# Two of eight key tiles of the attention turned by the DMA queue instead of TensorE

**Trace summary.** How to read it: one execution, slowest core, us unless ns; L and a number is a source line. 1 busy time by engine, 2 the same in 40 slices (tenths; PEclk the granted TensorE clock), 3 DMA queues, 4 the chain that set the end, 5 groups by cost and what they waited for, 6 DMA issues and landing times.

```text
span 207.7 us, 4189 instructions; the slowest of 8 cores (203.4 to 207.7 us)
## 1 busy us (share of the span) xinstructions
PE 195.3 (94%) x1582; PEld 150.3 (72%) x1582; DVE 140.9 (68%) x290; ACT 149.7 (72%) x278; POOL 61.0 (29%) x111
## 2 busy tenths in 40 slices
PE   8769999999997999999999999999999999999980
PEld 8546798866764767777677777767886767799970
DVE  0103977598978798889796776979678661261683
ACT  2204688897995999989997699999779893111462
POOL 1154548648400073031121001410910043512000
PEclk9969999999999999999999999999999999999998
DMA  4975899998899300000000000000199700000032
GB/s 93 265 135 138 199 206 144 257 260 224 164 222 254 147 0 0 3 0 3 0 0 3 2 2 3 0 0 3 30 287 228 266 0 3 3 0 0 2 104 101
DMA packets 9219, 19.47 MB, mean 94 GB/s; under 512 B 2192, under 2 KB 3664, under 8 KB 9072
## 3 DMA queue, kind: packets, MB, share of 16 engines
q0 software_dynamic: 3968, 10.16, 22.3%
q1 hardware_dynamic: 4368, 8.13, 13.9%
q10 hardware_dynamic: 864, 0.92, 1.9%
HBM read 12.52 MB, written 1.05 MB: 65 GB/s over the span
## 4 chain that ended last, share of the span: by engine, by line
PE 54%; SPq 13%; ACT 10%; DVE 9%; DMA 9%; issue 2%; ACTq 1%; DVEq 0%
PE bank L876 17%; PE pv L864 11%; PE scores L889 9%; PE bank L795 7%; SPq L286 6%; SPq L297 6%; ACT ring L516 5%; DMA xT_sb<-xT_dram 5%; DMA q_stack<-w_sb 4%; PE scores L898 4%; DVE ring L643 3%; PE bank L775 3%; PE bank L748 2%; ACT probsT L501 2%; ACT probsT L505 1%
## 5 line engine op out<-in xcount | busy, mean ns | idle before, releaser
L643 DVE CUSTOM_DVE_ANT_0 ring<-scores,mask 128x1024 f32<-128x1024 f32 x64 | 77.2, 1212 | 2.9 <-PE scores L889 2.6
L876 PE MATMUL bank<-ident,ring 128*128 128x128 f32 x512 | 77.5, 277 | 1.2 <-DVE probsT L667 0.7
L516 ACT ACTIVATE ring<-ring,low 128x1024 f32<-128x1024 f32 x64 | 73.8, 1153 | 5.4 <-DVE low L643 5.4
L876 PEld LDWEIGHTS bank<-ident,ring 128*128 128x128 f32 x512 | 59.6, 140 | 21.9 <-issue 12.7
L889 PE MATMUL scores<-k_stack,q_stack 128*128 128x512 f32 x128 | 59.0, 475 | 0.5 <-DVE low L643 0.5
L501 ACT ACTIVATE probsT<-bank 128x512 f32<-128x512 f32 x64 | 38.2, 597 | 8.8 <-PE bank L876 7.0
L667 DVE COPY probsT<-bank 128x512 f32<-128x512 f32 x42 | 28.9, 689 | 11.5 <-PE bank L876 11.2
L864 PE MATMUL pv<-probsT,v_rows 128*32 128x256 f32 x512 | 34.1, 385 | 0.1
L889 PEld LDWEIGHTS scores<-k_stack,q_stack 128*128 128x128 f32 x128 | 23.7, 190 | 1.5 <-DVE low L643 1.0
L381 POOL TENSOR_TENSOR guard<-sums,recip 128x8 f32<-128x8 f32 x8 | 1.6, 205 | 77.3 <-DVE recip L676 77.3
L864 PEld LDWEIGHTS pv<-probsT,v_rows 128*32 128x32 f32 x512 | 13.7, 109 | 13.3 <-issue 7.3
(11 more groups left out here) (93 smaller groups left out, 221.5 us busy)
## 6 DMA issues: line engine op xcount, KB each, us to landing
q_stack<-adjT_dram POOLq DMA_DIRECT2D x4, 512.0 KB, 7.8
k_stack<-adjT_dram POOLq DMA_DIRECT2D x4, 512.0 KB, 14.2
mask<-adj_dram POOLq DMA_DIRECT2D x6, 256.0 KB, 8.1
k_stack<-k_parts SPq DMA_DIRECT2D x8, 128.0 KB, 4.3
k_stack<-k_parts POOLq DMA_DIRECT2D x8, 128.0 KB, 4.3
rows<-x_dram SPq DMA_DIRECT2D x1, 1024.0 KB, 13.6
xT_sb<-xT_dram SPq DMA_DIRECT2D x3, 256.0 KB, 6.3
q_stack<-parts POOLq DMA_DIRECT2D x8, 96.0 KB, 4.4
```

The costliest lines, as they stand in the source:

```text
L516: act.activation(ring[:, e % RING, :], ring[:, e % RING, :], ACT.Exp, bias=low[:, e:e + 1], scale=-1.0, accum_out=sums[:, e // OCT % 2, e ...
L643: nc.vector.tensor_tensor_reduce(ring[:, e % RING, :], scores[:, e % 2, :], mask[:, query_tile(e), :], -SCALE, 3e38, ALU.add, ALU.min, low ...
L876: mm = nc.tensor.transpose(banks[bank][:, c * P:(c + 1) * P], ring[:, t % RING, k * P:(k + 1) * P], ident[:, :])
```

**Old kernel.**

| | us |
|---|---|
| median of 3 runs (lowest, highest) | 212.53 (211.21, 213.19) |
| the profiled execution | 209.72 |
| its span on the slowest core | 207.7 |
| lowest and highest span of the 8 cores | 203.4 to 207.7 |
| TensorE busy (share of the span) | 195.3 (94%) |
| ScalarE busy | 149.7 (72%) |
| VectorE busy | 140.9 (68%) |
| GpSimd (POOL) busy | 61.0 (29%) |

**Reference program.**

```python
def reference(x, adj, Wq, bq, Wk, bk, Wv, bv, Wo, bo, W, b):   # x (8, 1024, 256) f32, adj (1024, 1024) int32
    def attention(h):                                          # 8 heads of 32
        q, k, v = (split_heads(h @ M.T + m) for M, m in ((Wq, bq), (Wk, bk), (Wv, bv)))
        scores = jnp.einsum('bhqd,bhkd->bhqk', q, k) * (1.0 / np.sqrt(32))
        scores = jnp.where((adj == 0)[None, None, :, :], -jnp.inf, scores)
        out = jnp.einsum('bhqk,bhkd->bhqd', jax.nn.softmax(scores, axis=-1), v)
        return out.transpose(0, 2, 1, 3).reshape(b, n, 256) @ Wo.T + bo
    def messages(x):
        Wi, Wj = W[:, :256], W[:, 256:]
        mi, mj = jnp.einsum('bkd,od->bko', x, Wi), jnp.einsum('bkd,od->bko', x, Wj)
        a = adj.astype(x.dtype)
        return a.sum(axis=1)[None, :, None] * (mi + b) + jnp.einsum('ij,bjo->bio', a, mj)
    x = _layernorm(x + attention(x), axis=-1)
    return _layernorm(x + messages(x), axis=-1)
```

**Modification.** In units 16 to 55 TensorE turns six of the eight key tiles, three to a bank. The other two are turned by a transposing DMA of the SP queue, which takes the 256 single-precision columns as 512 half words. That puts the low and the high halves of a number in neighbouring partitions; two copies a unit bring every second partition together, and POOL interleaves the halves, a pair of units at a time, into the place of the turned tiles. The rows of the values for these two tiles are put in the same order of keys by eight small DMAs. VectorE waits for the DMA's read before it writes a ring slot again. Apart from this, loads of the opening are issued in another order and from other queues, eight warm-up matmuls are added, POOL's small steps are placed by unit, and in the second norm VectorE takes the next group's sum between two steps of a group; the sixth tile's norm goes to POOL.

```diff
...
-WARM_UPS = 52
+WARM_UPS = 60
 RING = 4
 LAG = 3
 PV_STEP = LAG + OCT
 PV_BATCH = 2
+XBAR_FROM, XBAR_END = 16, 56
+PE_TILES = NT - 2
+CROSSED, PAIRED, BEHIND = 8, 4, 4
+EDGE_STEP, JOIN_STEP, EDGES_STEP = 9, 9, 58
 BANKS = 3
...
+        v_last = [wv_sb[:, g, :].rearrange("p (k n) -> p k n", n=P) for g in range(G)]
+        crossed = [xT_sb[:, i // 2, i % 2, 0:QUARTER].bitcast(U16).rearrange("p (k n) -> p k n", n=P) for i in range(CROSSED)]
+        paired = [k_parts1[:, i // 2, i % 2 * HALF:(i % 2 + 1) * HALF].bitcast(U16).rearrange("p (b u k n) -> p b u k n", b=2, u=2, k=2) for i in range(PAIRED)]
+        def half_tiles(t, half):
+            n = (PE_TILES if XBAR_FROM <= t < XBAR_END else NT) // 2
+            return range(half * n, (half + 1) * n)
         def turned_place(t, half):
-            o, unit, keys = t // OCT, t % OCT, slice(half * NT // 2, (half + 1) * NT // 2)
+            tiles = half_tiles(t, half)
+            o, unit, keys = t // OCT, t % OCT, slice(tiles[0], tiles[-1] + 1)
             return probsT[:, unit, keys, :] if o % 2 == 0 else probsT[:, keys, unit, :]
+        def turned_tiles(bank, t):
+            return banks[bank][:, 0:len(half_tiles(t, 0)) * P].rearrange("p (k n) -> p k n", n=P)
+        def crossed_place(t):
+            o, unit = t // OCT, t % OCT
+            tiles = probsT[:, unit:unit + 2, PE_TILES:NT, :] if o % 2 == 0 else probsT[:, PE_TILES:NT, unit:unit + 2, :]
+            return tiles.bitcast(U16)
...
+            sp.wait_ge(xT_in[3], 16)
             load(wv_sb[:, :, :], wvT, wv_in)
+            load(bv_sb[:, :], bv.rearrange("(a n) -> a n", a=1).broadcast_to([P, D]), wv_in)
...
+            def cross(t):
+                sp.wait_ge(probs_made, t + 1)
+                if t == XBAR_FROM:
+                    sp.wait_ge(v_made, len(V_PIECES))
+                    sp.wait_ge(q_made, len(Q_PIECES))
+                if t - CROSSED >= XBAR_FROM and t % 2 == 0:
+                    pair = (t - CROSSED - XBAR_FROM) // 2
+                    sp.wait_ge(paired_in[pair % PAIRED], 64 * (pair // PAIRED + 1))
+                sp.dma_start_transpose(crossed[t % CROSSED], ring[:, t % RING, PE_TILES * P:N].bitcast(U16)).then_inc(crossed_in[t % RING], 16)
+            def bring_together(t, b):
+                pair = (t - XBAR_FROM) // 2
+                if b == 0:
+                    for u in (t, t + 1):
+                        sp.wait_ge(crossed_in[u % RING], 16 * ((u - XBAR_FROM) // RING + 1))
+                    if pair >= PAIRED:
+                        sp.wait_ge(joined, pair - PAIRED + 1)
+                both = xT_sb[b:P:2, t % CROSSED // 2, :, :].bitcast(U16).rearrange("m u (a x) -> m u a x", a=2)
+                for a in range(2):
+                    sp.dma_start(paired[pair % PAIRED][64 * a:64 * (a + 1), b, :, :, :].rearrange("p u k n -> p u (k n)"), both[:, :, a, :]).then_inc(paired_in[pair % PAIRED], 16)
+            for t in range(XBAR_FROM, XBAR_END + BEHIND):
+                if t < XBAR_END:
+                    cross(t)
+                if t - BEHIND >= XBAR_FROM:
+                    bring_together((t - BEHIND) // 2 * 2, t % 2)
             for first, end in LAST_GROUPS:
-                if end < NT:
+                if end < NT - 1:
                     sp.wait_ge(normed2, end)
+                elif end == NT - 1:
+                    sp.wait_ge(pool_normed, 1)
                 else:
                     sp.wait_ge(last_normed, 1)
                 sp.dma_start(out[:, first:end, :], rows[:, first:end, :]).then_inc(out_sent, 16)
...
+            pool.wait_ge(ident_in_sem, 16)
+            pool.wait_ge(eye_made, 1)
+            for blocks in (eyes[:, 2 * DH:4 * DH], eyes[:, 7 * DH:11 * DH]):
+                twice = blocks.rearrange("p (b n) -> p b n", b=2)[:, :, 0:DH]
+                pool.tensor_copy(twice, ident[0:DH, 0:DH].unsqueeze(1).broadcast_to([DH, 2, DH])).then_inc(eye_made, 1)
+            pool.wait_ge(xT_in[2], 16)
+            pool.wait_ge(xT_in[3], 16)
             for t in range(2):
-                pool.wait_ge(xT_in[2 * t + 1], 16)
-                if t == 1:
-                    pool.wait_ge(ident_in_sem, 16)
...
-            def guard_cols(o):
+            def know_edges(o):
                 has_edge = sums[:, o % 2, OCT:2 * OCT]
                 pool.wait_ge(lowered, OCT * (o + 1))
+                if o > 1:
+                    pool.wait_ge(guard_made, o - 1)
                 pool.tensor_scalar(has_edge, low[:, OCT * o:OCT * (o + 1)], NO_EDGE, None, ALU.is_lt).then_inc(edge_known, 1)
+            def guard_cols(o):
+                has_edge = sums[:, o % 2, OCT:2 * OCT]
                 pool.wait_ge(recip_made, o + 1)
                 pool.wait_ge(edge_known, o + 1)
                 pool.tensor_tensor(guard[:, :], has_edge, recip[:, OCT:2 * OCT], ALU.mult).then_inc(guard_made, 1)
...
                 pool.wait_ge(x1_turned, p + 1)
                 pool.tensor_tensor(rows[:, 2 * p:2 * p + 2, :], rows[:, 2 * p:2 * p + 2, :], deg_bias[:, :, :], ALU.add).then_inc(x1_biased, 1)
-            guard_cols(0)
-            guard_cols(1)
+            def join(t):
+                pair = (t - XBAR_FROM) // 2
+                pool.wait_ge(paired_in[pair % PAIRED], 64 * (pair // PAIRED + 1))
+                pool.wait_ge(pv_made, t - OCT + 2)
+                to = crossed_place(t)
+                halves = paired[pair % PAIRED]
+                if t // OCT % 2 == 0:
+                    pool.tensor_copy(to.rearrange("p u k (n b) -> p b u (k n)", b=2), halves.rearrange("p b u k n -> p b u (k n)")).then_inc(joined, 1)
+                else:
+                    for b in range(2):
+                        copy = pool.tensor_copy(to.rearrange("p k u (n b) -> p b u k n", b=2)[:, b], halves[:, b])
+                    copy.then_inc(joined, 1)
+            def order_values(n):
+                g, a, b = n // 4, n // 2 % 2, n % 2
+                pool.wait_ge(v_kept, len(V_PIECES))
+                pool.dma_start(v_last[g][64 * a:64 * (a + 1), b, :], v_rows[g][64 * b:64 * (b + 1), PE_TILES + a, :]).then_inc(v_last_in[g], 16)
+            for o in range(2):
+                know_edges(o)
+                guard_cols(o)
             pool.wait_ge(late_in, 3 * 16)
             pool.wait_ge(x_in, 16)
             pool.tensor_tensor(rows[:, :, :], rows[:, :, :], bo_sb[:, :].unsqueeze(1).broadcast_to([P, NT, D]), ALU.add).then_inc(x_biased, 1)
-            for p in range(PAIRS):
-                if p < PAIRS - 1:
-                    guard_cols(2 * p + 2)
-                scale_bias(p)
-                deviation(p)
-                if p < PAIRS - 1:
-                    guard_cols(2 * p + 3)
-                bias_x1(p)
-                if p == 1:
+            for u in range(EDGE_STEP + 2 * OCT, STEPS):
+                for s, work in ((EDGE_STEP, know_edges), (RECIP_STEP, guard_cols)):
+                    o, at = divmod(u - s, OCT)
+                    if at == 0 and 2 <= o < OCTETS:
+                        work(o)
+                for s, work in ((EPS_STEP - 1, scale_bias), (EPS_STEP + 1, deviation), (X1T_STEP + 1, bias_x1)):
+                    p, at = divmod(u - s, 2 * OCT)
+                    if at == 0 and 0 <= p < PAIRS - 1:
+                        work(p)
+                t = u - JOIN_STEP
+                if XBAR_FROM <= t < XBAR_END and t % 2 == 0:
+                    join(t)
+                if 0 <= t - XBAR_FROM < 4 * G:
+                    order_values(t - XBAR_FROM)
+                if u == EDGES_STEP:
                     pool.wait_ge(scored, UNITS - OCT)
                     for t in range(NT):
                         pool.dma_start(edges[t], adjT[t * P:(t + 1) * P, :]).then_inc(edges_in[t], 16)
-
+            for work in (scale_bias, deviation, bias_x1):
+                work(PAIRS - 1)
+            pool.wait_ge(rstd2_made, len(LAST_GROUPS) - 1)
+            pool.tensor_scalar(rows[:, NT - 2, :], rows[:, NT - 2, :], moments[:, NT - 2, 0:1], rstd[:, NT - 2:NT - 1],
+                               ALU.subtract, ALU.mult).then_inc(pool_normed, 1)
...
-            act.dma_start(wqk_sb[:, 1, :, :, :], wqk[:, 1, :, :, :]).then_inc(wqk_in[1], 16)
-
             act.wait_ge(zeroed, 1)
             act.activation(table_loader[:, :], warm_up[:, 0:1], ACT.Exp).then_inc(table_loaded, 1)
-            act.dma_start(bv_sb[:, :], bv.rearrange("(a n) -> a n", a=1).broadcast_to([P, D])).then_inc(wv_in, 16)
+            act.wait_ge(xT_in[1], 16)
+            act.dma_start(wqk_sb[:, 1, :, :, :], wqk[:, 1, :, :, :]).then_inc(wqk_in[1], 16)
             act.wait_ge(bias_in, 16)
...
-                    nc.scalar.activation(turned_place(t, 0), banks[bank][:, :].rearrange("p (k n) -> p k n", n=P), ACT.Copy).then_inc(turned_kept[bank], 1)
+                    nc.scalar.activation(turned_place(t, 0), turned_tiles(bank, t), ACT.Copy).then_inc(turned_kept[bank], 1)
...
-            def last_normalise(n):
+            def last_normalise(n, t):
```

(61 more changed lines are left out.)

**Effect.** The edit cost 16.6% of the run time.

| | before | after |
|---|---|---|
| median of 10 runs, us | 212.35 | 247.66 |
| ratio, 95% interval | | 1.166 (1.157 to 1.174) |
| spans of the cores in the profiled execution, us | 203.4 to 207.7 | 230.9 to 247.8 |

A forecast was written before the change was run, and what follows sets the result against it. The prediction took TensorE to bound units 16 to 55. Savings of 8.4 us there (11.4 less about 3 of stalls), 0.7 at the end and 0.3 in the opening made 9.4, so 203.1 us, range 199 to 213.

The forecast's parts named there:

- TensorE bounds these units, and a turned tile costs 0.143 us of it: Units 16 to 55: TensorE busy 49.94 of 50 us; two tiles fewer in 40 units save 11.4 us, 8.4 after stalls.
- What is added lies beside the path: Units 16 to 55: one 128 KB transpose and two 64 KB copies a unit on the nearly idle SP queue keep pace.
- the 2.04 that a unit was to take on TensorE: Crossed units: TensorE's new time put at 32.6 us for 16 units, against 37.2 before.
- The strongest way to slower: Crossed units: transpose outlasts a unit, VectorE waits for ring slots, 2.6 us against 2.33, 11 us lost; slower by over 1%: 0.14.
- The interleaved end saves 0.7 us: End, behind the last matmul: interleaving the chain of short VectorE and ScalarE steps, four microseconds long, saves 0.7 us.
- The regrouped opening gains 0.3 us: Opening of the kernel: the regrouped loads were claimed to be worth 0.3 us.

**Why the prediction was wrong.**

It said 203.1 us (199 to 213), faster with a chance of 0.77. The kernel takes 247.7, 17% slower than before.

**The main cause is that the SP queue issues too slowly.** Each crossed unit, one with two key tiles turned by the DMA, asks it for one transpose (1.2 us of the queue) and two copies (0.6 us each), with the gaps between them 2.6 us, and a unit had taken 2.25 on TensorE. VectorE can't overwrite a slot of the ring before the transpose has read it, so the pace of the queue becomes that of the kernel: units 20 to 56 went from 81.1 to 95.6 us, and on the slowest core VectorE waited 18.0 us for ring slots in them, where they had become 17.4 us longer. Moving one of the two copies to POOL's queue, with the adjacency loaded six steps later, brought them back to 81.5 us with the same bytes; with the later load alone they took 95.4, and with each copy cut to an eighth of its bytes on the same queue 94.9. So it is neither the copies' bytes nor the transpose's landing (2.5 us, well within a ring of four). The trace of before already had the price of such an instruction, on the slowest core (ns min/median/max):

```profile
L286 SPq DMA_DIRECT2D k_stack<-k_parts x8: 507/578/789, 26.6 to 38.3; - x8
```

**The second cause is the adjacency load on top of the crossing's tail.** The 4 MB were always loaded behind unit 55, when the DMA engines had nothing else to do. Now the last transposes and copies need the same engines: one wait of 15.8 us on the slowest core, units 56 to 63 at 27.4 us for 17.0. Loading six steps later gave 17.4 and a kernel of 236.3 us; crossing no unit past 47 gave 17.0 with the load where it was. The two causes together are 25 of the 35 us. On four of the cores part of this loss fell behind unit 63: the stage from there to the end took 45.6 to 51.1 us, and 42.6 to 42.7 on the other four.

Point by point:

- *TensorE bounds these units, and a turned tile costs 0.143 us of it.* The first half was right of the kernel before (TensorE busy 49.94 of 50 us). The price was too high: 0.143 is the average of four weight loads that take 0.57 us, but three take 0.47, so a tile less is worth 0.10, and two of them in 40 units 8 us and not 11.4. TensorE's busy time shows still less. In units 20 to 56 it was 81.0 us before and 76.0 with one copy moved to POOL's queue (medians over the cores): 5.0 less, where 0.286 us in each of 36 units is 10.3. And even with the queue relieved these units took 81.5 us, as before the change. The SP queue was then occupied for about 85% of the time and TensorE busy 47 of 50 us, so neither was full; what held the pace at that of before is open.
- *What is added lies beside the path: the memory queues are idle, and 128 KB land in 4.3 us.* This is the step that failed. It priced an idle queue by its bytes and its landing times, and not by the time each instruction occupies it. The trace of before had that time: a copy of 128 KB occupied the SP queue 0.58 us (the row above). Three such issues are 1.7 us, close under the 2.04 that a unit was to take on TensorE, with the transpose's own price still unknown; it was twice a copy's.
- *The strongest way to slower: a transpose longer than a unit on its one queue, 2.6 us a unit, 223 us.* The pace was right to the tenth (2.66 measured), but not its cause: the transpose alone occupies the queue for 1.2 us, less than a unit, and the two copies double it. So the number met the pace by luck. It was also set against 2.33 us a unit, where units 20 to 56 of before took 2.25: the loss is 0.4 us a unit and not 0.27. The 223 us left out the adjacency load, as the prediction asked of the new transfers only whether the queues were idle while units 16 to 55 run, and not what follows them.
- *The interleaved end saves 0.7 us.* The chain behind the last matmul fell by 1.0 us (3.86 to 2.87). But POOL's new norm of one tile puts POOL's closing drain, 7.1 us, at the end of the span. With TensorE turning all eight tiles again and the rest of the change kept, the stage from unit 63 on took 42.0 us for 40.4, and a drain of 6.4 us ended it. A missed cost, not in the sum.
- *The regrouped opening gains 0.3 us.* Wrong in sign: unit 0 starts about 1 us earlier, and unit 16 comes 2.6 us later. With TensorE turning all tiles the stage is as long (42.5 us from unit 0 to 16, for 38.8), so this loss is of the opening and not of the crossing. Which load causes it stays open.
- Another 3.5 us went between units 16 and 20, where the first transposes are issued 1 us behind the 512 KB of the second layer's weights on the same queue, and land in 6.9 us (median of the six issued up to 80 us) and not in 2.5. With TensorE turning all tiles that stage took 8.6 us for 8.2. That it is the weights is read from the order in the trace; no run moved them.

The Trainium skill's page Advanced Engine Details and Errata, section X-Bar Transpose (TRN2), says that transposing DMAs are as fast as regular ones. In landing the trace of after agrees (2.5 us for 128 KB, beside 2.1 for copies of half that). In what they occupy of the issuing queue, 1.2 us against 0.6, the trace shows the larger price, and this time on the queue was the one that counted. The Trainium skill's page DMA: Bandwidth & Descriptors, section Issuing engines are not separate DMA queues, says that transfers of all issuing engines run interleaved on the same 16 DMA engines; the 15.8 us wait of an SP transfer beside a load issued by POOL agrees in that they share the engines. It adds that issuing from several engines saves only the sequencer's time, "which is usually small relative to the DMA itself". The measurement decides otherwise for short transfers in a row: that time was the pace of the kernel, and a second issuer took 14 us off the units.

**What to carry to other kernels.**

Before work goes to a DMA queue, add up what the instructions of one period occupy of that queue (rows of the queue in the timeline, start to start) and set the sum against the period: an idle DMA share (0.02 here before) and a short landing (4.3 us) say nothing of it. Then look for the next bulk load on any queue, since a small transfer that the path waits for can be held by it, as here for 15.8 us. And work given to POOL at the very end brought POOL's closing drain with it here.

**What the runs showed of the hardware.**

- What a copy occupies of its queue did not depend on its bytes: copies of 64 partitions took 0.59 us of SP's queue at 64 KB and 0.60 at 8 KB (medians, in as many packets), a transpose of 128 KB 1.2 us. From POOL such a copy took 0.62 us of POOL itself.
- POOL's closing drain was longer the more DMAs POOL had issued: 6.4 to 6.5 us with 62 of them, 7.1 with 70, 10.4 with 110, 11.6 with 150. It cost nothing before the change, where it ran from 183.1 to 189.6 of 204.1 us.
- With the queue as the limit TensorE was busy 40.90 of 50 us, and its granted clock in 100 to 150 us was 0.89 as a mean, between its upper level of 2.4 GHz (1.00) and the lower of 1.2; with one copy moved it was busy 46.91 us and the clock 1.00 again. How much of the 14.5 us of units 20 to 56 is the lower clock wasn't taken apart.
